# Gate stage moved into the last steps of a delta-rule recurrence, with seven places for the rows that go out

**Profile.** How to read it: one execution, slowest core, us unless ns; L and a number is a source line. 1 busy time by engine, 2 the same in 40 slices (tenths; PEclk the granted TensorE clock), 3 DMA queues, 4 the chain that set the end, 5 groups by cost and what they waited for, 6 DMA issues and landing times. The chain is left out here.

```text
span 450.1 us, 20125 instructions
## 1 busy us (share of the span) xinstructions
PE 373.6 (83%) x8144; PEld 293.3 (65%) x8144; DVE 283.4 (63%) x627; ACT 190.0 (42%) x444; POOL 241.7 (54%) x285
## 2 busy tenths in 40 slices
PE   3989898873878999999945827899999999999970
PEld 1556666541756787777724513699899998987750
DVE  5696679874445657788655888265756757555440
ACT  4576777421446678777624510133133131321110
POOL 3432336993499615554505303447878778676221
PEclk9998999855865589999985558699999999999895
DMA  7934236493626327787302401214333343334110
GB/s 234 298 134 147 105 119 160 139 275 116 122 82 183 103 77 221 221 250 243 113 1 72 181 35 26 57 28 54 63 58 52 62 58 60 46 44 53 18 22 9
DMA packets 39313, 48.85 MB, mean 109 GB/s; under 512 B 12790, under 2 KB 34886, under 8 KB 39000
## 3 DMA queue, kind: packets, MB, share of 16 engines
q1 hardware_dynamic: 29370, 30.34, 22.2%
q0 software_dynamic: 9488, 16.52, 18.3%
q10 hardware_dynamic: 400, 1.23, 1.0%
HBM read 30.05 MB, written 16.45 MB: 103 GB/s over the span
## 5 line engine op out<-in xcount | busy, mean ns | idle before, releaser
L1750 POOL DMA_INDIRECT out<-yo,give x39 | 68.6, 1759 | 45.7 <-DVE yo L1722 32.6
L1604 PE MATMUL ps<-xs,w_up 128*128 128x256 f16 (+1 forms) x552 | 77.9, 260 | 3.8 <-ACT xb L1663 2.3
L1663 ACT ACTIVATE xb<-xs 64x256 f16<-64x256 f16 (+1 forms) x23 | 8.8, 384 | 127.4 <-DVE xs L1687 127.4
L1604 PEld LDWEIGHTS ps<-xs,w_up 128*128 x552 | 53.1, 98 | 13.7 <-issue 4.9
L1729 POOL DMA_INDIRECT row<-d_x,take x39 | 39.6, 1015 | 33.8 <-DVE take L1451 22.2
L1722 DVE TENSOR_SCALAR yo<-ps,slot_gate 128x192 f32<-128x192 f32 x39 | 14.8, 414 | 51.8 <-PE ps L1624 51.8
L1714 DVE TENSOR_TENSOR hl<-hw,hh 128x512 f16<-128x512 f32 (+1 forms) x69 | 42.3, 614 | 2.4
L1624 PE MATMUL ps<-pjh,hh 128*128 x234 | 42.7, 249 | 0.4 <-DVE hl L1714 0.4
L1624 PE MATMUL ps<-pjh,hl 128*128 x234 | 42.4, 248 | 0.0
L1624 PE MATMUL ps<-pjl,hh 128*128 x234 | 42.4, 248 | 0.0
L1604 PE MATMUL ps<-xb,w_up 66*128 66x256 f16 (+1 forms) x138 | 36.1, 262 | 0.0
(11 more groups left out here) (252 smaller groups left out, 939.6 us busy)
## 6 DMA issues: line engine op xcount, KB each, us to landing
d_kv<-kvw SPq DMA_DIRECT2D x8, 384.0 KB, 2.5
d_pt<-w_up SPq DMA_DIRECT2D x16, 192.0 KB, 2.7
kvt<-d_kv SPq DMA_DIRECT2D x16, 192.0 KB, 4.0
pt<-d_pt SPq DMA_DIRECT2D x16, 192.0 KB, 3.6
pjs<-wproj POOLq DMA_DIRECT2D x5, 576.0 KB, 6.6
fcs<-wfc POOLq DMA_DIRECT2D x6, 384.0 KB, 4.9
w_up<-wfc SPq DMA_DIRECT2D x4, 384.0 KB, 5.4
d_q<-qw SPq DMA_DIRECT2D x8, 192.0 KB, 2.7
```

The source lines that it names most:

```text
L1604: last = nc.tensor.matmul(ps[:, NP * u + m // 2, (m % 2) * n:(m % 2 + 1) * n], w[k][:, m * 128:(m + 1) * 128], x, start=(k == 0), stop=(k ...
L1663: nc.scalar.activation(xb[s % 2][0:64, 0:width(s)], xs[s % 2][0:64, width(s):2 * width(s)], ACT.Copy).then_inc(xb_in, 1)
L1750: nc.gpsimd.indirect_dma_start(out, bass.IndirectOffsetOnAxis(ap=give[:, at:at + 1], axis=0), yo[s % YB][:, half, :], None, compute_op=ALU ...
```

**Timings so far.**

| | us |
|---|---|
| median of three runs | 450.08 (446.82, 450.08, 450.12) |
| the profiled execution, whole | 451.87 |
| its span, first to last instruction | 450.1 |
| PE busy in the span | 373.6 (83%) |
| DVE busy | 283.4 (63%) |
| POOL busy | 241.7 (54%) |
| ACT busy | 190.0 (42%) |
| statistics of the last tile end | 234.84 |
| first instruction after the block's end (DVE) | 236.07 |
| last scores copied | 254.89 |
| top-two choice begins | 255.01 |

**Reference program.**

```python
x = x + conv(_ln_c(x), Wq, Wk, Wv, Wb, Wo)      # recurrence, 16 chunks, then o @ Wo
t = tokens(x)
xf = _ln_t(t)                                   # (v - mean) / sqrt(var + 1e-5), per token
scores = xf @ gate_w.T + gate_b                 # [2048, 8]
top_s, top_i = top_k(scores, 2)
gates = softmax(top_s)
for j in range(8):
    h = gelu(xf @ w_fc[j].T + b_fc[j]);  y = h @ w_proj[j].T + b_proj[j]
    out = out + comb[:, j:j+1] * y
t = t + out
```

**Change tried.** The gate stage leaves the third stage. Its tiles are taken in pairs p = 0 to 7 (pair p is tiles 2p and 2p + 1), and all eight pairs are written, without loops, into the code of the recurrence's block, before the point where the engines wait for each other. Statistics are taken twice: of tiles 0 to 11 in step 13, and of tiles 12 to 15 after step 15. Pairs 0 and 1 are normalised by DVE in step 14, pairs 2 to 5 by ACT (scale and bias in one instruction for a tile), pairs 6 and 7 by DVE after the second statistics. Each pair has a buffer `xw[p]` of its own, in the memory of the inverses; the turned halves have three places (XB), and the rows that go out seven (SB), in memory that the experts' weights have left. One instruction for a pair now does what two or more did for a tile: 96x512 for the halves, 128x384 for the rows, one transfer to `d_x` instead of two. The scores of all pairs are collected in two banks of PSUM and copied twice instead of sixteen times. POOL's preparation of the gate's weights and biases moves from after the loop of steps into steps 8 and 10. The last half of the last expert's weights (`expert_high(15)` on ACT, `expert_low(15)` on DVE) moves to other places in steps 14 and 15. The semaphores of the gate stage are no longer among those that `start_at_one` starts: 25 are left.

The diff, cut to what the argument needs (buffers and declarations left out):

```diff
@@ sync, end of the recurrence's block
                             inverse_in(c + 4)
+                    for p in range(B):
+                        sp.wait_ge(r16_done, p + 1)
+                        sp.dma_start(d_x[:, 2 * p:2 * p + 2, :], x16[p % SB][:, :, :]).then_inc(st_x[p % SB], 16)
                     start_at_one(sp)
@@ gpsimd
+                    nc.gpsimd.memset(x_16[HC:HC + 1, 0:XB * halves], 1.0).then_inc(one_rows, 1)
+                    pool.wait_ge(one_rows, 1)
+                    for p in range(B):
+                        wait_normed(pool, p)
+                        pool.wait_ge(r16_high, p + 1)
+                        if p:
+                            pool.wait_ge(r16_done, p)
+                        nc.gpsimd.tensor_tensor(x16[p % SB][:, :, C:2 * C], xw[p][:, :, :], x16[p % SB][:, :, 0:C],
+                                                ALU.subtract).then_inc(r16_done, 1)
@@ vector
+                    def low_halves(p):
+                        dve.wait_ge(xh_done, p + 1)
+                        if p >= XB:
+                            dve.wait_ge(sc_done, p - XB + 1)
+                        nc.vector.tensor_tensor(xl[p % XB].rearrange("c h j n -> c (h j n)"), ps[0:HC, p % XB, :],
...
+                    def normed(p, done):
+                        for j in range(2):
+                            t = 2 * p + j
+                            last = nc.vector.tensor_scalar(xw[p][:, j, :], r_sb[:, t, :], mean[:, t:t + 1], rstd[:, t:t + 1],
+                                                           ALU.subtract, ALU.mult)
+                        last.then_inc(done, 1)
...
+                        if c == 2 * SOON + 1:
+                            dve.wait_ge(bn_done, 2 * SOON)
+                            norm_statistics(chain, mv2, 0, 2 * SOON)
+                            count[0] += 1
                         if c:
                             o_low(c - 1)
+                        if c == NC - 1:
+                            low_halves(0)
+                            expert_low(2 * E - 1, (1,))
...
+                        if c == 2 * SOON + 1:
+                            dve.wait_ge(sq2, 1)
+                            nc.vector.reciprocal(rstd[:, 0:2 * SOON], rstd[:, 0:2 * SOON]).then_inc(sq2, 1)
+                            dve.wait_ge(sq2, 2)
+                            nc.vector.scalar_tensor_tensor(tmpb[:, 0:2 * SOON], mean[:, 0:2 * SOON], -1.0, rstd[:, 0:2 * SOON],
+                                                           ALU.mult, ALU.mult).then_inc(sq2, 1)
                         for i in low_at(c):
                             expert_low(i)
+                        if c == NC - 2:
+                            dve.wait_ge(last_inv, 2 * (CH - 1))
+                            for p in range(EARLY):
+                                normed(p, xw_early)
                         if c:
                             y_in(c - 1)
+                        if c == NC - 2:
+                            expert_low(2 * E - 1, (0,))
                     o_low(NC - 1)
+                    low_halves(1)
                     y_in(NC - 1)
+                    dve.wait_ge(bn_done, NC)
+                    norm_statistics(chain, mv2, 2 * SOON, NT)
+                    low_halves(2)
+                    dve.wait_ge(sq2, 4)
+                    nc.vector.reciprocal(rstd[:, 2 * SOON:NT], rstd[:, 2 * SOON:NT]).then_inc(sq2, 1)
+                    dve.wait_ge(sq2, 5)
+                    for p in range(SOON, B):
+                        normed(p, xw_late)
+                    for p in range(3, B):
+                        low_halves(p)
+                        if p == SOON:
+                            gated(0, SOON)
+                    gated(SOON, B)
                     dve.wait_ge(fs_lo, 3 * E)
-                    dve.wait_ge(bn_done, NC)
...
-                    norm_statistics(chain, mv2, 0, NT)
-                    dve.wait_ge(sq2, 1)
-                    nc.vector.reciprocal(rstd[:, :], rstd[:, :]).then_inc(sq2, 1)
@@ scalar
+                    def rows_high(p):
+                        wait_normed(act, p)
...
+                        if p >= SB:
+                            act.wait_ge(st_x[p % SB], 16 * (p // SB))
+                        nc.scalar.activation(x16[p % SB][:, :, 0:C], xw[p][:, :, :], ACT.Copy).then_inc(r16_high, 1)
+
+                    def high_halves(p):
+                        act.wait_ge(x_t, p + 1)
...
+                            if c == NC - 2:
+                                expert_high(2 * E - 1)
                             w_turned(c + 1)
+                        else:
+                            high_halves(0)
+                            normed(3)
+                            rows_high(0)
                         o_in(c)
+                        if c == NC - 2:
+                            normed(2)
...
                     o_high(NC - 1)
-                    act.wait_ge(mv2, 6)
-                    nc.scalar.activation(rstd[:, :], tmpa[:, :], ACT.Sqrt, bias=eps_c[:, 1:2]).then_inc(sq2, 1)
+                    high_halves(1)
+                    normed(4)
+                    high_halves(2)
+                    normed(5)
+                    high_halves(3)
+                    rows_high(1)
+                    act.wait_ge(mv2, 12)
+                    nc.scalar.activation(rstd[:, 2 * SOON:NT], tmpa[:, 2 * SOON:NT], ACT.Sqrt, bias=eps_c[:, 1:2])\
+                        .then_inc(sq2, 1)
+                    rows_high(2)
+                    high_halves(4)
+                    rows_high(3)
+                    high_halves(5)
+                    rows_high(4)
+                    rows_high(5)
+                    high_halves(6)
+                    rows_high(6)
+                    high_halves(7)
+                    rows_high(7)
@@ tensor
-                    step(NC - 1, 1, NC // 2 - 1, False)
-                    turn_o(NC - 1, 1, NC // 2 - 1)
-                    project(NC - 1, 1, NC // 2 - 1)
+                    w_state(*end)
+                    turn_o(*former)
+                    turned_rows(0)
+                    output(*end)
+                    project(*former)
+                    turn_o(*end)
+                    turned_rows(1)
+                    scores(0)
+                    project(*end)
+                    for p in range(2, SOON):
+                        turned_rows(p)
+                        scores(p - 1)
+                    scores(SOON - 1)
+                    for p in range(SOON, B):
+                        turned_rows(p)
+                    for p in range(SOON, B):
+                        scores(p)
```

More of the change, by code:

```diff
@@ L132, in program @@
         tri = sb("tri", [128, TP], f16)
+        sc = sb("sc", [128, NT, E])
         bridge = ctx.enter_context(ExitStack())
@@ L1079, in expert_high, with normed @@
                             nc.scalar.activation(pjh[:, e, :], pj, ACT.Copy, scale=WSCALE).then_inc(fs_hi, 1)
+                    def normed(p):
+                        act.wait_ge(sq2, 3)
+                        if p == EARLY:
+                            act.wait_ge(last_inv, 2 * (CH - 1))
+                        elif p == B // 2:
+                            act.wait_ge(m_beta, NC)
+                        for j in range(2):
+                            t = 2 * p + j
+                            last = nc.scalar.activation(xw[p][:, j, :], r_sb[:, t, :], ACT.Identity, bias=tmpb[:, t:t + 1],
+                                                        scale=rstd[:, t:t + 1])
+                        last.then_inc(xw_soon, 1)
+                    def rows_high(p):
+                        wait_normed(act, p)
+                        if p == 0:
+                            act.wait_ge(fs_lo, 21)
+                        if p >= SB:
[3 more added lines that the diff above has]
+                        act.wait_ge(x_t, p + 1)
+                        if p == 0:
+                            act.wait_ge(fs_lo, 21)
+                        if p >= XB:
+                            act.wait_ge(sc_done, p - XB + 1)
+                        nc.scalar.activation(xh[p % XB][0:HC, :, :, :].rearrange("c h j n -> c (h j n)"), ps[0:HC, p % XB, :],
+                                             ACT.Copy).then_inc(xh_done, 1)
                     nc.scalar.activation(woh[:, :, :], wo_sb[:, :, :], ACT.Copy, scale=WSCALE)
@@ L1218, in project, with turned_rows, scores @@
                         last.then_inc(y_done, 1)
+                    def turned_rows(p):
+                        wait_normed(pe, p)
+                        if p >= XB:
+                            pe.wait_ge(xl_done, p - XB + 1)
+                        for hf in range(2):
+                            for j in range(2):
+                                at = (2 * hf + j) * TP
+                                last = nc.tensor.transpose(ps[0:HC, p % XB, at:at + TP], xw[p][:, j, hf * HC:(hf + 1) * HC],
+                                                           ident)
```

(31 more changed lines are left out.)

190 lines of the change are left out of this document (79 added, 111 removed).

**Predicted.** No single engine bound the gate stage; its chain of hand-overs did, up to the top-two choice at 255.01 us. The terms put that choice at 248.65, 6.4 us gained, giving a median of 443.7 us; range with rivals 439.5 to 448.0.

**Outcome.** New time over old: 0.9865, so faster.

The changed kernel takes 443.44 us (median of 4 runs, 442.05 to 446.66) against 449.76 us (446.82 to 450.12, 4 runs) for the kernel before on the same chip: ratio 0.9865, 95% interval 0.9823 to 0.9907. The forecast was 443.7, and faster by over 1%; the interval's near end is 0.93%. The time is right. Two of the terms behind it are not, and one of those had the right size for the wrong reason.

What follows compares the result with a forecast made beforehand.

Steps and rivals of the forecast that it cites:

- The recurrence: Steps 13 to 15, up to the last statistics: +0.8 us, so they end at 235.64 instead of 234.84.
- Step 13: Recurrence: statistics of tiles 0 to 11 free in DVE's wait for ACT; reciprocal and product uncovered, +0.4 us.
- Step 14: Recurrence: four normalisations and a weight instruction fill DVE's gaps, about even; ACT's share of the last expert free.
- The four transposes ahead of output(15): Step 15 on PE: some 0.5 us of transposes with about 0.1 free there, so +0.4 us.
- the hole: PE's 1.15 us stop inside step 15's `output`, at an instruction fetch; expected to stay, with no further hole counted.
- Normalisations: DVE's four normalisations behind the second statistics and reciprocal: 1.24 us.
- POOL and SP: End of gate stage: POOL's last subtraction 1.05 us plus 0.25, SP's transfer issue 0.33 plus 0.1, 25 increments 1.5.
- The block's end: Behind the last transfer: SP's 25 increments 1.5 us, then 0.6 for the end, so `top` starts at 248.65.
- The clock: Rival: full clock in the gate stage gains 1.6 us, half the experts' clock fall 2.8 more; 440.9 us, chance 0.20.
- The pairs: Rival: in-order queues hold pairs 3 to 7 at 2.35 us each, 11.8 us; 1.8 gained, 448.3 us, chance 0.23.
- The experts: Rival: experts begin at half clock; 12.8 busy us of it cancel the gain, 15 give 451.2 us; chance 0.04.
- The sum: All terms together: first `top` at 248.65 instead of 255.01, 6.4 us gained, median 443.7 us; chance 0.53.

Runs made afterwards that it cites:

- the fillers: Changed kernel plus 16 matmuls of 512 columns that nothing reads, in TensorE's waits ahead of the scores of pairs 2, 3, 5 and 6: 440.89 us, ratio 0.9792.

**Why the prediction was right, and where it was not.**

- **The recurrence** (sum: +0.8, last statistics at 235.64). From `uo` of step 13 to the last statistics' end: 21.53 us before, 22.12 after, +0.59. Step 13 lost 0.24 where 0.4 was charged: right. Step 14 was called even and lost 0.79 in this execution, with PE at half clock in part of it (granted 0.68); the seven versions with full clock there took 5.79 to 6.36 us, around the 6.03 of before, so even is about right. The four transposes ahead of output(15) were charged 0.4 and cost nothing. The prediction read the hole as a fetch, which the packets bear out, and kept it; but it added to the hole what the hole hides. From `uo` of step 15 to the end of the last statistics 0.43 was won instead, 0.17 of it in the statistics, which now cover 4 tiles and not 16.
- **Reciprocal**: forecast 1.16 us from the last statistics to its end, measured 1.19.
- **Normalisations**: the term that was mis-sized. 1.24 was read from a place where POOL rested; here POOL subtracts at the same time and they take 2.19. From there on each link of the chain is 0.9 to 1.1 us later, counted from the last statistics: the transposes of pair 5 end at 5.49 us (forecast 4.46), those of pair 7 at 9.15 (8.11), ACT's last rows at 10.24 (9.21). The spacing between them is right to 0.1 us.
- **POOL and SP**: the last subtraction was priced at 1.05 + 0.25 and took 0.91 + 0.32. SP's transfer and increments took what was said.
- **The block's end**: forecast as SP's 25 increments and then 0.6, 2.05 us in all; measured 2.06 from SP's last transfer to `top`. The number held by luck, the cause did not: the increments are over 0.2 us ahead of POOL's drain, which sets the end, and from the last drain to `top` it is 0.26 to 0.28 us, not 0.6. By the increments alone `top` would have come about 0.2 earlier. The sign named in the prediction, 2.5 us of idle time and a releaser that is not a scores matmul, came out at 2.56 and could not tell the two apart. A drain of POOL of that length stands in the trace of the kernel before as well (among the instructions of L804), where the recurrence hid it:

```profile
L804 POOLq DRAIN  x1: 2097/2097/2097, 221.0 to 221.0; - x1
```

The change moved POOL's last work to the block's end, and the prediction priced SP's way into that end and not POOL's.

- **The rivals.** The clock did not turn kind by itself: it was 0.52 in the gate stage, and the stages behind were as before. Made kind by the fillers, it was worth 0.95 us there, where the rival had 1.6. The pairs did not hold each other up: from the last normalisation (236.46) to the last scores (244.36) the late pairs took 7.90 us, where the rival had 11.8. The experts were not held up: the stretch behind `top` kept its length. The seven places removed ACT's 3.1 us of waiting, worth about 2.1 us.
- **The sum**: gain of the stage 5.71 instead of 6.4, which is the normalisations' 0.95 less what the recurrence and POOL gave back. The median still fell on the forecast. Part of that is chance: the start of step 13 alone moved by up to 4.8 us between versions of the changed kernel, which do the same work ahead of it.

**What to carry to other kernels.**

When work is moved to the end of a block, look up each engine's drain in that block's end, not only the queue that is known to be long: a drain that was hidden in the middle of another engine's loop lies on the path when its engine finishes last. Where two ends lie within 0.2 us of each other, moving one shows nothing or only part of its gain. A hole in TensorE's stream that waits for instructions hides what is put ahead of it. A VectorE duration read from a stretch in which GpSimd rests is a lower bound for a stretch in which it works.

**What the runs showed of the hardware.**

- GpSimd's drain at this block's end ended 2.13 us behind its last operation in every changed version, whether that operation took 0.91 or 1.02 us and whether the drain mattered or not; in the kernel before it took 2.10 us, begun 0.2 us after GpSimd's last operation. At the end of the program's last block it took 6.43 us; at the ends of two earlier blocks it ended 0.08 us behind the last operation or took 0.04. GpSimd issues transfers in the blocks with the long drains (the experts' weights; the rows that are gathered) and none in the two with the short ones. Whether that makes the difference was not tried.
- Four `tensor_scalar` of 128x192 on VectorE: 1.25 us alone, 2.19 beside GpSimd's subtractions, where two of the four end 0.12 us behind GpSimd's. A subtraction of 128x384 on VectorE with both inputs in SBUF took 0.60 to 1.26 us, and in all six cases ended 0.41 to 0.42 us behind the GpSimd subtraction that it overlapped.
- TensorE's stream stood still for 0.28 to 1.25 us in eleven of the thirteen kernels, at a fixed place in its instructions, until 1.19 to 1.46 us after a 16 KiB packet of instructions had arrived.
